# Splitting more of the single products into high and low parts

**Profile.** How to read it: one execution, slowest core, us unless ns; L and a number is a source line. 1 busy time by engine, 2 the same in 40 slices (tenths; PEclk the granted TensorE clock), 3 DMA queues, 4 the chain that set the end, 5 groups by cost and what they waited for, 6 DMA issues and landing times.

```text
span 1746.5 us, 17195 instructions
## 1 busy us (share of the span) xinstructions
PE 1657.3 (95%) x5312; PEld 982.0 (56%) x5312; DVE 1268.8 (73%) x1085; ACT 302.1 (17%) x401; POOL 580.4 (33%) x922
## 2 busy tenths in 40 slices
PE   5899999999999999999999999999999899899995
PEld 2344554655666667677777878885344344344442
DVE  4666776787777878788788878896666666566664
ACT  0000110221122222233333333431000000000000
POOL 2033033034041340404040414094063463363363
PEclk9999999999999999999999999999999999999998
DMA  9999999899889888888877787679999999999993
GB/s 270 319 290 275 278 272 276 243 262 247 211 236 254 227 225 214 228 218 211 226 197 202 189 219 187 186 192 239 262 288 291 269 296 290 246 292 300 281 312 102
DMA packets 475947, 428.84 MB, mean 246 GB/s; under 512 B 54288, under 2 KB 472976, under 8 KB 475856
## 3 DMA queue, kind: packets, MB, share of 16 engines
q1 hardware_dynamic: 235584, 207.98, 45.2%
q10 hardware_dynamic: 235440, 207.92, 44.2%
q0 software_dynamic: 4832, 11.84, 2.2%
HBM read 419.40 MB, written 8.13 MB: 245 GB/s over the span
## 4 chain that ended last, share of the span: by engine, by line
PE 72%; DMA 14%; ACTq 6%; DVE 4%; issue 2%; ACT 1%; POOL 1%; SPq 0%; POOLq 0%
PE sums L305 71%; DMA a_full<-adj 13%; ACTq L279 5%; DVE a_full L437 2%; DVE a_lo L442 2%; PE fin L359 1%; ACTq L285 1%; ACT a_hi L376 0%; ACT act_out L404 0%; ACT part L390 0%; POOL sq L244 0%; SPq L279 0%; DMA y_out<-y 0%; POOL y_out L588 0%; POOL sq L241 0%
## 5 line engine op out<-in xcount | busy, mean ns | idle before, releaser
L437 DVE STREAM_TRANSPOSE a_full<-a_full 128x1024 f32<-128x1024 f32 (+1 forms) x800 | 969.6, 1217 | 411.5 <-DMA a_full<-adj 408.6
L305 PE MATMUL sums<-a_full,x_full 128*128 128x512 f32 x2176 | 959.0, 598 | 59.8 <-DVE a_full L437 59.7
L305 PEld LDWEIGHTS sums<-a_full,x_full 128*128 128x128 f32 x2176 | 412.0, 192 | 573.7 <-issue 561.8
L376 ACT ACTIVATE a_hi<-a_full 128x1024 fp32r<-128x1024 f32 x240 | 249.1, 1058 | 622.2 <-PE sums L305 291.5
L442 DVE TENSOR_TENSOR a_lo<-a_full,a_hi 128x1024 fp32r<-128x1024 f32 x240 | 314.8, 1312 | 43.2 <-ACT a_hi L376 43.2
L544 POOL DMA_DIRECT2D partial<-part x15 | 9.9, 658 | 612.2 <-ACT part L390 612.2
L305 PE MATMUL sums<-a_hi,x_lo 128*128 128x512 f32 x480 | 198.4, 413 | 3.1 <-ACT a_hi L376 3.0
L305 PE MATMUL sums<-a_lo,z_hi 128*128 128x512 f32 x480 | 193.6, 403 | 7.6 <-DVE a_lo L442 7.6
L305 PE MATMUL sums<-a_lo,x_hi 128*128 128x512 f32 x480 | 191.5, 399 | 0.0
L305 PE MATMUL sums<-a_hi,x_hi 128*128 128x512 f32 x480 | 190.1, 396 | 0.0
L305 PE MATMUL sums<-a_hi,z_hi 128*128 128x512 f32 x480 | 188.6, 393 | 0.0
(11 more groups left out here) (58 smaller groups left out, 557.4 us busy)
## 6 DMA issues: line engine op xcount, KB each, us to landing
a_full<-adj SPq DMA_DIRECT2D x1536, 128.0 KB, 5.4
a_full<-adj ACTq DMA_DIRECT2D x1536, 128.0 KB, 6.3
a_full<-adj SPq DMA_DIRECT2D x64, 64.0 KB, 3.6
a_full<-adj ACTq DMA_DIRECT2D x64, 64.0 KB, 4.3
partial<-part POOLq DMA_DIRECT2D x15, 256.0 KB, 5.7
part<-partial POOLq DMA_DIRECT2D x15, 256.0 KB, 6.8
y_out<-y POOLq DMA_DIRECT2D x60, 64.0 KB, 5.4
x_full<-x SPq DMA_DIRECT2D x32, 64.0 KB, 10.0
```

The source lines that it names most:

```text
L305: return nc.tensor.matmul(dst, left, right, start=start, stop=False, skip_group_check=True)
L376: nc.scalar.activation(high_of(pair), pair_of(a_full, unit), ACT.Copy).then_inc(hi_done, 1)
L437: nc.vector.transpose(place, place).then_inc(turned, 1)
```

**Starting point.**

| | before |
|---|---|
| median of 3 runs | 1742.52 us (1737.73 to 1749.77) |
| profiled execution, time | 1748.32 us |
| profiled execution, span | 1746.5 us |
| PE (TensorE matmul) busy | 1657.3 us, 95% |
| DVE (VectorE) busy | 1268.8 us, 73% |
| POOL (GpSimd) busy | 580.4 us, 33% |
| ACT (ScalarE) busy | 302.1 us, 17% |
| granted TensorE clock, mean | 0.991 |
| HBM traffic | 245 GB/s over the span |

**Computes.**

```python
def _L0_gnn_ref(X, A_hat, w, W_agg):
    agg = jnp.matmul(jnp.matmul(A_hat, X), W_agg)
    agg = jax.nn.relu(agg)
    s = jax.nn.sigmoid(w)[:, None]
    return s * agg + (1.0 - s) * X

def _L1_gnn_ref(features, adj, weight):
    support = jnp.matmul(features, weight)
    adj_norm = adj / jnp.sum(adj, axis=1, keepdims=True)
    out = jax.nn.relu(jnp.matmul(adj_norm, support)) + EPS
    return out
x = _layernorm(x + _L0_gnn_ref(x, adj, L0_gnn_w, L0_gnn_W_agg), axis=-1)
x = _layernorm(x + _L1_gnn_ref(x, adj, L1_gnn_weight), axis=-1)
```

**Change tried.**

`split_to(r, c)` says how many of the four units of a single block are split: none for an even column block or a row block below 4, two for row blocks 4 to 9, all four from row block 10 on. A split single makes three products with x instead of one float32 product. The x of those column blocks is split by GpSimd in two steps, ahead of row block 4 and ahead of row block 10; as `x_lo` takes the place of `x_full`, the residual is rebuilt from both parts there.

```diff
+HALF_FROM, ALL_FROM = 4, 10
...
+def split_to(r, c):
+
+    return 0 if c % 2 == 0 or r < HALF_FROM else UT // 2 if r < ALL_FROM else UT
...
         self.both = not group.second and c < group.r
-        self.split = self.both
+
+
+        self.split = self.both or (not group.second and t < split_to(group.r, c))
...
+    ahead = {}
+    for r in (HALF_FROM, ALL_FROM):
+        done = {unit.c: unit.u for unit in units if unit.group.job == r - 1}
+        ahead[r - 1] = [(c, split_to(r - 1, c), split_to(r, c), done[c])
+                        for c in sorted(done, key=lambda c: done[c]) if c > r - 1 and c % 2]
+    n_ahead, count = {}, 0
+    for r in sorted(ahead):
+        for c, a, b, _ in ahead[r]:
+            count += 1
+            for t in range(a, b):
+                n_ahead[c, t] = count
...
+                if not unit.both and t % 2 == 0:
+                    pe.wait_ge(x_split, n_ahead[c, t])
...
+            def split_x(c, a, b):
+                part = slice(a, b)
+                step(g.tensor_tensor(x_hi[:, c, part], x_full[:, c, part], wide_zero[:, part], ALU.add))
+                step(g.tensor_tensor(x_lo[:, c, part], x_full[:, c, part],
+                                     x_hi[:, c, part].bitcast(F32), ALU.subtract))
+
             def row_block0(j):
...
-                step(g.tensor_tensor(v[:, :, :], x_full[:, r], wide(keep[:, r, :]), ALU.mult))
+                done = split_to(r, r)
+                if done:
+                    step(g.tensor_tensor(v[:, 0:done, :], x_hi[:, r, 0:done].bitcast(F32),
+                                         x_lo[:, r, 0:done].bitcast(F32), ALU.add))
+                    if done < UT:
+                        step(g.tensor_copy(v[:, done:UT, :], x_full[:, r, done:UT]))
+                    step(g.tensor_tensor(v[:, :, :], v[:, :, :], wide(keep[:, r, :]), ALU.mult))
+                else:
+                    step(g.tensor_tensor(v[:, :, :], x_full[:, r], wide(keep[:, r, :]), ALU.mult))
...
-                rest = slice(0, UT)
-                if r < NB - 1:
-                    step(g.tensor_tensor(x_hi[:, r, rest], x_full[:, r, rest], wide_zero[:, rest], ALU.add))
-                    step(g.tensor_tensor(x_lo[:, r, rest], x_full[:, r, rest],
-                                         x_hi[:, r, rest].bitcast(F32), ALU.subtract))
+                if r < NB - 1 and done < UT:
+                    split_x(r, done, UT)
...
             for j in range(NB - 1):
+                for c, a, b, last in ahead.get(j, []):
+                    pool.wait_ge(mul_done, last + 1)
+                    split_x(c, a, b)
+                    pool.sem_inc(x_split, 1)
                 row_block0(j)
```

More of the change, by code:

```diff
@@ L197, in build @@
         z_ready = sem("z_ready")
+        x_split = sem("x_split")
         y_stored = sem("y_stored")
```

**Effect.** Change in run time: +0.58%.

The kernel after the change takes 1752.93 us, median of 6 runs (1747.73 to 1758.17), against 1742.66 us before, median of 6 (1737.73 to 1749.77). The ratio is 1.0058, 95% interval 1.003 to 1.0086: 10 us slower, although TensorE has less to do. The profiled execution of the change took 1747.73 us (span 1745.9), the fastest of its six, and that of before 1748.32, 5.7 us above the median of before. So the two spans cannot be compared as they stand; stages can.

A forecast was written before the change was run, and what follows sets the result against it. TensorE was taken to bound the kernel where the change acts: 1742.5 - 16.8 = 1725.7 us if all is kept; losing about half of 5.3 us in row blocks 4 to 6 and 2 us in waits gave 1730 us, range 1722 to 1742.

The forecast's parts named there:

- TensorE stays last: In the changed rows: TensorE still finishes after VectorE, which is near 90% busy, so TensorE's saving shortens the kernel.
- mixed rows: Rows also holding column pairs with both products: VectorE needs 9.4 us there against TensorE's 11.3.
- The size of the TensorE saving: Row blocks 4 to 15: 108 units split, 60 in 4 to 9 and 48 in 10 to 15, 0.155 us each, 16.8 us.
- Half of the gain in 4 to 6: Row blocks 4 to 6, DMA near its limit: about half of the 5.3 us from 34 units is lost.
- Two microseconds for waits for new low parts: Changed rows: TensorE loses another 2 us waiting for the low parts that the added splits need.
- The strongest way to slower: 42 changed pairs: subtractions behind transposes awaiting DMA stall TensorE 1 us each, giving 1768 us; slower by over 1%: 0.09.

**Why the prediction was wrong.**

The forecast was 1730 us, 0.7% faster; the kernel became 0.6% slower (1752.93 against 1742.66 us).

**The main cause.** In row blocks 10 to 15 ScalarE's program order puts the high copy (`a_hi`) of an odd column block's last two units behind the issue of the next load: eight DMA issues, 3.75 us, that can begin only when the group before is done. In one such place the copy came at 780.15 us, after issues begun at 776.29, and TensorE lost 1.07 us waiting for it and then for the low part (`a_lo`) made from it. There are nine such places (the profile shows nine waits for a high copy), which lose 9.9 and 10.8 us in two traces by the starts of the products, more than the 7.4 us that the split was to save there. That is some 10.4 of the 15.3 us between those 7.4 us and the 7.9 us by which the stage is longer. With this copy alone moved ahead of the load, row blocks 10 to 15 fell from 508.3 (mean of two traces) to 498.0 us and the kernel from 1752.93 to 1741.72 us. In the Trainium skill, "PSUM — Partial Sum Buffer", section "Engine vs sequencer instructions", the queues of ScalarE, VectorE and GpSimd are called strict FIFO; the trace agrees, the copy starting 0.1 us after the eighth issue.

**TensorE stays last.** This is the step that failed: that TensorE would go on setting the pace in the changed rows and keep its saving. It compared engine totals: 7.0 us of VectorE against 6.2 of TensorE in a pair of columns with one fully split, made good in mixed rows. The totals were not what mattered: VectorE was busy 431 of 500 us and stood waiting for ScalarE's copies for 66 us of them. Once the copy was moved, it was busy 441 us and TensorE got through more products in the same time. ScalarE's added copies got no term, and its share was low (27 of 80 us); but its share leaves out the DMA issues that it makes, and the order among them. A queue at a third of its time delayed the engine that is always busy.

**The size of the TensorE saving**, 0.155 us per unit and 16.8 us in all, was an upper bound that little of the time followed. By two traces each, row blocks 4 to 6 gave 0.7 of 5.3 us, 7 to 9 gave 3.3 of 4.0, and 10 to 15 lost 7.9 instead of giving 7.4. Half of the gain in 4 to 6 was expected to be lost; nearly all of it was (with nothing split before row block 10, these three took 205.2 us, less than the 206.0 with the change). DMA there is at 0.90 to 0.98 of its time, and TensorE's waits from 275 to 480 us rose from 4.6 and 4.0 us in two traces before to 8.0 and 7.9 us. Making the low parts earlier, with the copy moved too, took the waits for them from 8.8 to 3.9 us, but all waits together only to 7.0 us, and the clock fell once in that trace. So whether DMA or the waits hold the stage is open.

**Two microseconds for waits for new low parts.** Too small. The low parts cannot come before the high copies; besides the nine places, waits of 5.2 us at products with z remained between 700 and 1200 us even with the copy moved (4.7 us with the change as it was, 1.8 us before it). Most of them end a chain that begins with ScalarE's reading of the finished sums, which stands behind the load's issues as well (issues from 773.21 us for 3.75 us, reading at 777.07). With only half of a block split from row block 10 on, the stage took 499.8 us, 0.6 less than before instead of 3.7.

**The strongest way to slower** had the right shape and the wrong place for the loss: it blamed VectorE's transposes and their DMA at all 42 changed pairs, 1 us each. It is ScalarE's issues, at nine pairs, some 1.1 us each; from 700 to 1200 us VectorE waited for DMA only 2.0 us in all. From 275 to 480 us, where the saving was not kept, it waited 31.7 us for DMA (50.2 us before the change); whether that delays low parts there is part of what stays open.

**What is not accounted for.** Row blocks 4 to 15 are 3.9 us longer in the traces, and the medians differ by 10.3 (interval about 5 to 15). The remaining 6 us could not be placed. Both traces of before are of executions above its median (by 6 and 11 us), and those of the change lie on either side of its own, so that the traced executions differ by only 2.0 us on average. And the stages where DMA is full differ by up to 12 us among eight traces, with no order between before and after. Some of that goes with the clock: row blocks 0 to 3 took 273.2 to 275.6 us in the three traces whose mean granted clock was 1.00 over the first 270 us, and 279.2 and 281.2 us in the two with 0.98.

**What to carry to other kernels.**

When work is added to an engine that also issues DMAs, look at its program order, not at its busy share: a copy that is written after a load's issue cannot start before that load may start, and then waits for every issue. Put the copy that the next product needs ahead of the load. And price an exchange of engines at the group's own timeline, since a saving on TensorE smaller than one late hand-over (here 0.62 us per fully split column block against 1.07) is lost by one wait.

**What the runs showed of the hardware.**

A subtraction of VectorE that reads two operands took 2.15 us when it began together with a GpSimd operation (both at 779.13 us, the latter for 1.05 us) and 1.18 us at 782.37 us, with no GpSimd operation beside it; the longer one is longer by about as much as GpSimd ran. In the Trainium skill, "SBUF — State Buffer", section "Who interferes with whom", a VectorE instruction with two inputs in SBUF contends with a GpSimd instruction that reads SBUF; the trace agrees.

With the copies and low parts made earlier, the granted clock was 0.76 of full speed on average from 359 to 366 us, so for a part of those 7 us it was at 1.2 GHz, right after a stretch in which TensorE had been busy only 4.97 of 7 us. Two waits of about 1.1 us each had come one after the other, and the fall cost 1.7 us on top of them. In the second trace of the change two waits in a row, of 0.51 and 1.45 us, were followed by a fall too (0.78 from 815 to 822 us, 1.5 us). So a late hand-over can cost more than the wait itself.
